# The last mixture of experts: rows loaded ahead, each block's results scattered to their final places by GpSimd, three routing groups instead of five

**Profiler page.** How to read it: one execution, slowest core, us unless ns; L and a number is a source line. 1 busy time by engine, 2 the same in 40 slices (tenths; PEclk the granted TensorE clock), 3 DMA queues, 4 the chain that set the end, 5 groups by cost and what they waited for, 6 DMA issues and landing times. The chain is left out here.

```text
span 2791.1 us, 49540 instructions
## 1 busy us (share of the span) xinstructions
PE 2333.4 (84%) x18069; PEld 1552.7 (56%) x18069; DVE 1790.1 (64%) x4431; ACT 1527.0 (55%) x2803; POOL 631.4 (23%) x727
## 2 busy tenths in 40 slices
PE   6978999998999877698798789999999986655555
PEld 5745666766666544576566655555555555433333
DVE  6857767664434288575676989999999975300002
ACT  4535666674333266444344589999999972211111
POOL 2214433332221133331331321111111112300004
PEclk9989999999999999899999989999999998755667
DMA  3121111112100210210102346676766650100013
GB/s 146 42 84 38 39 51 52 54 35 86 57 27 12 77 53 23 76 41 19 46 25 68 114 143 117 120 123 111 126 121 119 113 114 30 61 30 30 31 32 100
DMA packets 350767, 194.36 MB, mean 70 GB/s; under 512 B 267824, under 2 KB 344384, under 8 KB 349504
## 3 DMA queue, kind: packets, MB, share of 16 engines
q1 hardware_dynamic: 347456, 182.80, 27.0%
q0 software_dynamic: 3072, 8.39, 0.9%
HBM read 76.44 MB, written 50.20 MB: 45 GB/s over the span
## 5 line engine op out<-in xcount | busy, mean ns | idle before, releaser
L3397 DVE CUSTOM_DVE_ANT_0 arena<-psum,attend_zero,queries_step 128x1024 f32<-128x1024 f32 x512 | 621.8, 1280 | 11.2 <-PE psum L3446 10.8
L3371 ACT ACTIVATE attend_ex<-arena,attend_mx 128x2048 uint16<-128x2048 f32 x256 | 522.2, 2040 | 7.2 <-issue 3.5
L3446 PE MATMUL psum<-keys_turned,queries_ahead 96*128 96x512 bf16 x1024 | 315.7, 390 | 41.9 <-DVE attend_mx L3397 25.0
L3471 PEld LDWEIGHTS psum<-values,attend_pw 128*128 128x128 f16 x4096 | 177.8, 96 | 122.8 <-issue 5.6
L3349 POOL TENSOR_SCALAR attend_mx<-attend_mx 128x1 f32<-128x1 f32 x256 | 73.9, 289 | 569.3 <-DVE attend_mx L3397 569.3
L3462 PE MATMUL psum<-keys_turned,ident_b 96*128 96x512 bf16 x510 | 194.5, 381 | 0.0
L3471 PE MATMUL psum<-values,attend_pw 128*128 128x16 f16 x4096 | 178.5, 170 | 0.2 <-DVE attend_pw L3418 0.2
L3456 PE MATMUL psum<-ident_b,attend_ex 128*128 128x128 bf16 x2128 | 165.5, 221 | 3.9 <-ACT attend_pw L3376 1.9
L1987 DVE TENSOR_TENSOR moe_bh<-moe_bsg,psum 128x176 f32<-128x176 f32 x39 | 13.2, 338 | 238.6 <-ACT moe_bsg L1841 238.6
L3376 ACT COPY attend_pw<-psum 128x512 f32<-128x512 f32 x263 | 159.5, 610 | 12.0 <-PE psum L3456 12.0
L3456 PEld LDWEIGHTS psum<-ident_b,attend_ex 128*128 128x128 bf16 x2128 | 141.9, 98 | 41.0 <-ACT attend_ex L3371 7.4
(11 more groups left out here) (536 smaller groups left out, 5259.3 us busy)
## 6 DMA issues: line engine op xcount, KB each, us to landing
spread_rows<-zeros SPq DMA_DIRECT2D x17, 1024.0 KB, 4.7
arena<-in_moe SPq DMA_DIRECT2D x1, 6344.0 KB, 20.9
residual<-stored_rows SPq DMA_DIRECT2D x48, 128.0 KB, 1.7
queries_turned<-queries_rows SPq DMA_DIRECT2D x16, 384.0 KB, 3.3
queries_ahead<-queries_turned SPq DMA_DIRECT2D x16, 384.0 KB, 4.1
arena<-in_gqa SPq DMA_DIRECT2D x1, 5440.0 KB, 16.9
moe_rows<-spread_rows SPq DMA_DIRECT2D x39, 128.0 KB, 2.0
spread_rows<-moe_yk SPq DMA_DIRECT2D x39, 128.0 KB, 1.7
```

The source lines that it names most:

```text
L3371: nc.scalar.activation(ex[:, u % ER:u % ER + 2], kept[:, u % KR:u % KR + 2], ACT.Exp, bias=mx[:, t % 2, h, 2:3], scale=-1.0, accum_out=sum ...
L3397: nc.vector.tensor_tensor_reduce(kept[:, u % KR], S[:, u % 2], zero[:].to_broadcast([P, UK]), steps[:, t, h:h + 1], 3.0e38, ALU.add, ALU.m ...
L3446: last = nc.tensor.matmul(S[:, u % 2, b * 512:(b + 1) * 512], qt[:, t % 2, h * P:(h + 1) * P], KT[:, c:c + 4, h // 2], start=True, stop=True)
L3471: last = nc.tensor.matmul(O[:, h * HD:(h + 1) * HD], pT[u % ER][:, c], V[:, kc, h * HD:(h + 1) * HD], start=kc == 0, stop=kc == B - 1)
```

**Starting point.**

| what | value |
|---|---|
| time, median of 3 runs | 2786.05 us (2783.5 to 2789.41) |
| the profiled execution: its time, its span | 2792.81 us, 2791.1 us |
| mean granted TensorE clock | 0.917 |
| blocks of the last mixture | about 2423 to 2735 us of the span |
| TensorE busy in 2500 to 2600 us | 58.45 us of 100 |
| tail after the blocks | about 2735 to 2791 us |

**Task.**

```python
def _L3_ffn_ref(hidden_states, gate_w, expert_gate, expert_up, expert_down, shared_gate, shared_up, shared_down):
    # H = 256, I = 176, E = 8, TOP_K = 2, N_SHARED = 2
    x = hidden_states.reshape(-1, hdim)
    probs = jax.nn.softmax(x @ gate_w.T, axis=-1)
    routing_weights, selected = jax.lax.top_k(probs, TOP_K)
    routing_weights = routing_weights / (routing_weights.sum(axis=-1, keepdims=True) + 1e-20)
    combine = jnp.sum(jax.nn.one_hot(selected, E, dtype=routing_weights.dtype) * routing_weights[..., None], axis=1)
    out = jax.nn.silu(x @ shared_gate.T) * (x @ shared_up.T) @ shared_down.T
    g = jnp.einsum('nh,eih->nei', x, expert_gate)
    u = jnp.einsum('nh,eih->nei', x, expert_up)
    y = jnp.einsum('nei,ehi->neh', jax.nn.silu(g) * u, expert_down)
    out = out + jnp.einsum('neh,ne->nh', y, combine)

x = x + _L3_xattn_ref(_layernorm(x), ctx_2048, ...)
x = x + _L3_ffn_ref(_layernorm(x), ...)
```

**Patch.** Each row of the table gets two more words: the final place of its result (token, and first or second choice) and its routing weight, so a row is 258 words and is scattered from a copy of the token's row made by ScalarE for the second choice. Rows that no token takes keep an out-of-range place from the clearing. A block's results are multiplied by the weight while they leave PSUM and GpSimd scatters them by an indirect transfer to a second table in DRAM, ordered by choice and token; out-of-range rows are dropped. SyncE then only loads: eight row buffers instead of four, and in the tail one plain load of both rows for each token tile in place of two gathers. The routing runs in three groups (6, 6 and 4 tiles) instead of five; the running count by tile becomes one sum per group, with more small matmuls on TensorE. In the front, residual and placement move ahead of the norm, and the shared expert's down product moves behind the next projection; the block table is computed after the ninth tile's shared product.

```diff
 ROWS_SPREAD = (E * B + E) * P
+RW = D + 2
+TAKEN = 2 * B * P
 W_MOE3 = dict(wp=DC * D, bp=D, gate=DC * E, sgu=DC * 2 * ISH, sd=3 * D, ex=E * XW)
...
     STRIDE = B * P
-    GROUPS = [(0, 4), (4, 8), (8, 12), (12, 14), (14, 16)]
+    GROUPS = [(0, 6), (6, 12), (12, B)]
     SHARED_CHUNKS = [(0, P), (P, P), (2 * P, ISH - 2 * P)]
-    RR_, YR = 4, 4
-    front_shared = NI
+    RR_, YR = 8, 4
     blocks_at = 11
...
         sm = sb("sm", [P, 2, PAIR])
-        tok = sb("tok", [P, B, D])
+        rowed = sb("rowed", [P, B, 2, RW])
+        tok = rowed[:, :, 0, 0:D]
         tokT = sb("tokT", [P, B, DC, P])
...
         at_i = sb("at_i", [P, 2, B], mybir.dt.int32)
-        wt = sb("wt", [P, 2, B])
+        wt = rowed[:, :, :, D + 1].rearrange("p t c -> p c t")
         be = sb("be", [P, 6, E])
...
         yk = sb("yk", [P, YR, D])
-        yg = sb("yg", [P, 4, 2, D])
+        yg = spare[:, 0:8 * D].rearrange("p (t c d) -> p t c d", t=4, c=2)
         acc = sb("acc", [P, 2, D])
...
                 if n >= RR_:
-                    sp.wait_ge(s["rows_turned"], n - RR_ + 1)
+                    sp.wait_ge(s[f"kept_stored{n % YR}"], (n - RR_) // YR * 16 + 16)
                 at = sp.value_load(bi[0:1, 1, n:n + 1], min_val=0, max_val=ROWS_SPREAD - P)
                 sp.dma_start(rows[:, n % RR_], spread[bass.ds(at, P)]).then_inc(s[f"rows_loaded{n % RR_}"], 16)
-                return at
-
-            def keep(n, at):
-                sp.wait_ge(s["block_kept"], n + 1)
-                sp.dma_start(spread[bass.ds(at, P)], yk[:, n % YR]).then_inc(s[f"kept_stored{n % YR}"], 16)
+
+            def collect(t):
+                if t >= 4:
+                    sp.wait_ge(s["y"], t - 3)
+                both = taken[0:TAKEN].rearrange("(c t p) d -> t p c d", c=2, p=P)
+                sp.dma_start(yg[:, t % 4], both[t]).then_inc(s[f"gathered{t % 4}"], 16)
 
...
             sp.wait_ge(s["scattered"], 2 * B * 16)
-            place = {}
-            for n in range(NB + 3):
-                if n < NB:
-                    place[n] = load_rows(n)
-                if n >= 3:
-                    keep(n - 3, place[n - 3])
+            for n in range(NB):
+                load_rows(n)
+            for r in range(YR):
+                sp.wait_ge(s[f"kept_stored{r}"], (NB - r + YR - 1) // YR * 16)
+            for t in range(4):
+                collect(t)
             for t in range(B):
+                if t + 4 < B:
+                    collect(t + 4)
                 store(t)
...
                 pool.wait_ge(s["placed"], g + 1)
+                pool.wait_ge(s["weights"], g + 1)
                 for t in range(*GROUPS[g]):
-                    pool.wait_ge(s["tok"], t // PAIR + 1)
+                    pool.wait_ge(s["copied"], t // PAIR + 1)
                     for c in range(2):
                         nc.gpsimd.indirect_dma_start(out=spread[:, :], out_offset=bass.IndirectOffsetOnAxis(ap=at_i[:, c, t:t + 1], axis=0),
-                                                     in_=tok[:, t], in_offset=None).then_inc(s["scattered"], 16)
-
-            def gather(t):
-                if t >= 4:
-                    pool.wait_ge(s["y"], t - 3)
-                for c in range(2):
-                    nc.gpsimd.indirect_dma_start(out=yg[:, t % 4, c], out_offset=None, in_=spread[:, :],
-                                                 in_offset=bass.IndirectOffsetOnAxis(ap=at_i[:, c, t:t + 1], axis=0)).then_inc(s[f"gathered{t % 4}"], 16)
+                                                     in_=rowed[:, t, c], in_offset=None).then_inc(s["scattered"], 16)
+
+            def send_back(n):
+                pool.wait_ge(s["block_kept"], n + 1)
+                nc.gpsimd.indirect_dma_start(out=taken[:, :], out_offset=bass.IndirectOffsetOnAxis(ap=rows[:, n % RR_, D:D + 1].bitcast(mybir.dt.int32), axis=0),
+                                             in_=yk[:, n % YR], in_offset=None, bounds_check=TAKEN - 1, oob_is_err=False).then_inc(s[f"kept_stored{n % YR}"], 16)
 
             bias(0)
+            nc.gpsimd.iota(rowed[:, :, :, D].bitcast(mybir.dt.int32), pattern=[[P, B], [B * P, 2]], base=0, channel_multiplier=1)
             nc.gpsimd.memset(every[:], 1.0).then_inc(s["bounds"], 1)
...
                     scatter(g)
-            for r in range(4):
-                pool.wait_ge(s[f"kept_stored{r}"], (NB - r + YR - 1) // YR * 16)
-            for t in range(B):
-                gather(t)
+            for n in range(NB):
+                send_back(n)
 
...
                     turned_tok(i - 1)
+                    second_rows(i - 1)
                     if i < NI:
...
                         chained(nc.vector.scalar_tensor_tensor(rest, pick[:, 0, a:b], -2.0, prob, ALU.mult, ALU.add))
-                chained(nc.vector.tensor_tensor(sel[:, a:b], pick[:, 0, a:b], pick[:, 1, a:b], ALU.add))
-                for t in range(a, b):
-                    chained(nc.vector.tensor_tensor(cum[:, t + 1], cum[:, t], sel[:, t], ALU.add))
-                nc.vector.memset(k["scratch"][:, 2:3], 0.0).then_inc(s["chosen"], 1)
+                nc.vector.tensor_tensor(sel[:, a:b], pick[:, 0, a:b], pick[:, 1, a:b], ALU.add).then_inc(s["chosen"], 1)
+                dve.wait_ge(s["chosen"], g + 1)
+                chained(nc.vector.tensor_reduce(rs[:, 5, 0:E], sel[:, a:b].rearrange("p t e -> p e t"), X, ALU.add))
+                nc.vector.tensor_tensor(cum[:, g + 1], cum[:, g], rs[:, 5, 0:E], ALU.add).then_inc(s["counted"], 1)
                 chained(nc.vector.scalar_tensor_tensor(rs[:, 6, a:b], rs[:, 3, a:b], 1e-20, rs[:, 4, a:b], ALU.add, ALU.add))
                 chained(nc.vector.reciprocal(rs[:, 7, a:b], rs[:, 6, a:b]))
-                chained(nc.vector.tensor_tensor(wt[:, :, a:b], rs[:, 3:5, a:b], rs[:, 7, a:b].unsqueeze(1).to_broadcast([P, 2, m]), ALU.mult))
+                nc.vector.tensor_tensor(wt[:, :, a:b], rs[:, 3:5, a:b], rs[:, 7, a:b].unsqueeze(1).to_broadcast([P, 2, m]), ALU.mult).then_inc(s["weights"], 1)
 
...
                     dve.wait_ge(s[f"kept_stored{n % YR}"], n // YR * 16)
-                nc.vector.tensor_copy(yk[:, n % YR], YB).then_inc(s["block_kept"], 1)
+                nc.vector.tensor_scalar(yk[:, n % YR], YB, rows[:, n % RR_, D + 1:RW], None, ALU.mult).then_inc(s["block_kept"], 1)
 
...
                         dve.wait_ge(s["y"], t - 1)
-                    nc.vector.scalar_tensor_tensor(acc[:, t % 2], yg[:, t % 4, 0], wt[:, 0, t:t + 1], xk[:, t], ALU.mult, ALU.add).then_inc(s["first_added"], 1)
+                    nc.vector.tensor_tensor(acc[:, t % 2], yg[:, t % 4, 0], xk[:, t], ALU.add).then_inc(s["first_added"], 1)
                 for t in ts:
...
                         dve.wait_ge(s[f"stored{t % 4}"], t // 4 * 16)
-                    nc.vector.scalar_tensor_tensor(y[:, t % 4], yg[:, t % 4, 1], wt[:, 1, t:t + 1], acc[:, t % 2], ALU.mult, ALU.add).then_inc(s["y"], 1)
+                    nc.vector.tensor_tensor(y[:, t % 4], yg[:, t % 4, 1], acc[:, t % 2], ALU.add).then_inc(s["y"], 1)
 
             dve.wait_ge(s["tables"], 1)
-            for i in range(NI + 1):
-                if i < NI:
-                    if i < front_shared and i >= 1:
-                        shared_product(i - 1)
-                    stats(i)
+            for i in range(NI):
+                if i >= 1:
+                    shared_product(i - 1)
+                stats(i)
+                if i >= 2:
+                    residual(i - 2)
+                    for g in group_after(i - 2):
+                        place(g)
                 if i >= 1:
...
                         shift(g)
-                if i < NI:
-                    norm(i)
-                if i >= 2:
-                    residual(i - 2)
-                    for g in group_after(i - 2):
-                        place(g)
-                if i == NI:
-                    shared_product(i - 1)
+                norm(i)
                 if i >= 1:
...
                         choose(g)
-            residual(front_shared - 1)
-            for g in group_after(NI - 1):
-                place(g)
-            blocks()
-            for t in range(front_shared, blocks_at):
+            residual(NI - 2)
+            keep_logits(NI - 1)
+            last = len(GROUPS) - 1
+            shift(last)
+            choose(last)
+            shared_product(NI - 1)
+            place(last)
+            for t in range(NI, blocks_at):
                 shared_product(t)
-                if t > front_shared:
-                    residual(t - 1)
+                residual(t - 1)
+                if t == NI:
+                    blocks()
             residual(blocks_at - 1)
...
                     pe.wait_ge(s["place"], 3 * g - 1)
+                if g >= 1:
+                    pe.wait_ge(s["counted"], g)
                 for t in range(a, b):
                     nc.tensor.matmul(PLACE[:, t], before[:], sel[:, t], start=True, stop=False)
```

(70 more changed lines are left out.)

**Estimate beforehand.** The prediction saw the last mixture's blocks bound by TensorE waiting for loads queued behind stores; 2786 - 190 (blocks) - 15 (tail) - 5 (front) = 2576 us. It forecast 2578 us, range 2545 to 2645.

**Effect.** The kernel now needs 7.9% less time.

The changed kernel took 2567.41 us (median of 4 runs, 2566.15 to 2568.11) against 2786.51 us before; the ratio is 0.9213, with a 95% interval of 0.9197 to 0.9229. The profiled execution took 2568.11 us, its span is 2566.4 us, and the mean granted clock rose from 0.917 to 0.954.

The account below looks back on a forecast made before the run.

Parts of the forecast that it names:

- The main cause: Last mixture's 39 blocks: TensorE waits once per block for a load queued behind an earlier block's store, 8 to 9 us per block.
- The clock as a second loss: Blocks: idle TensorE gets clock 0.59, 1.00 when dense; if it stayed half, about 5.3 us per block, time near 2665.
- Time per block: Blocks: 2.75 us from row transpose to down product's end at full clock; 39 make 107 us, estimated 120 with stalls.
- The stalls taken over from the old tail: Blocks: stalls like those late in the tail raise the estimate from 107 to 120 us.
- Row buffers and GpSimd's speed: Blocks: GpSimd's 0.95 us transfers plus 0.30 between fit 2.75 us; a buffer's store and load, 7 us, fit four blocks, 11 us.
- The tail: Tail after the blocks: 32 gathers become 16 plain loads, 15 us less of 56.
- The front: Front of the mixture: three routing groups and the moved shared down product give perhaps 5 us, less four more scatters.
- the rest stays the same: Stages ahead of the last mixture: the sum from 2786 us gives them no term.
- the gain in the blocks: Last mixture's 39 blocks: about 190 us saved of 312.
- The prediction's slow case: Blocks: scattered stores with discarded rows hold GpSimd beyond 9 us per block; about 2810 us, chance of slower 0.03.

**Why the prediction was right, and where its terms were off.**

**The main cause.** The kernel went from 2786.51 to 2567.41 us, and 208 us of that lie in the 39 blocks (311.7 to 103.3 us). Before, the row load of each block was queued on SyncE behind the store of an earlier block, and that store waited for the block's result; so TensorE waited for nearly every load, 125 us in 34 blocks, and because it idled its granted clock was 0.59 to 0.63 (1.00 is 2.4 GHz). Both losses come from that order alone. The old kernel with its stores put just two places later in SyncE's sequence took 2575.89 us instead of 2788.76 us (its median beside that run), with a granted clock of 1.00 in the blocks, and the changed kernel with one wait put back, which holds each load until the block four places earlier is copied out, took 2759.04 us instead of 2567.41 us. The prediction named this wait, and it was right in that.

**The clock as a second loss.** The prediction took the slow products (2.35 us for gate and up, at a clock of 0.59) as a consequence of the idling that would go with it. It did: 1.19 us at 1.00 after the change. That the idling was the cause, and not the load's presence, is shown by the old kernel with dummy matmuls in the wait: the load stayed in the chain, the clock was 1.00, a block took 6.43 us, all blocks 237.2 us instead of 311.7, and the whole 2711.96 us. Some 75 us of the 208 gained in the blocks are therefore clock. The Trainium skill, "TensorE: Matmul & The Clock Gate", section "HAM oscillation — how this bites in real kernels", describes a matmul kernel that waits for a load at each tile and starts each tile at the slow clock; this case's trace agrees, with 0.59 in the waiting blocks and 2.35 us for the gate and up that follow each load.

**Time per block: mis-sized.** The prediction took 2.75 us per block, from a row transpose to the end of the down product behind it, and 13 us more for stalls: 120 us. Measured were 2.49 us per block and 103.3 us in all. Start to end counts the last matmul's pipelined end; the next transpose starts 0.17 us before it, so start to start is the right length. The stalls taken over from the old tail did not come in the blocks. 39 rounds of 2.49 are 97 us; the other 6 lie in the first rounds, where the clock was 0.66 for 9.6 us, and in the last, where the steps that lag behind run out.

**Row buffers and GpSimd's speed.** The prediction held that a store and a load fit into the turn of a buffer, and that GpSimd keeps up. Both held: GpSimd needed 0.98 us per block of 2.49, and a load was issued 4.4 us ahead of its use. For store and load the prediction took 7 us out of 2.1 and about 4, which add up to 6; measured were 4.1 us from the start of a block's scatter (2512.94) to the issue of the load that waits for it (2517.08), and 2.1 us for the load. But this half of the change was not needed for the blocks: the old four buffers and SyncE's stores gave 102.8 us once the order was changed.

**The tail: 15 us forecast, 20.7 us between the two traces.** The old kernel's 32 gathers took 0.95 us each and 0.30 between them, on one engine; sixteen plain loads took their place. With the gathers put back into the changed kernel the tail took 54.2 us instead of 35.7 and the whole 2581.48 us, so this term is real, some 14 us by the medians. The 20.7 are too many: two other runs of the old kernel, with edits in the blocks alone, had tails of 50.7 and 50.4 us, so that some 15 us are the gathers'. The rest goes with 8.6 us in the chain of the old kernel's traced tail that the profile puts down to another core or an unknown queue; what that was stays open. The Trainium skill, "DMA: Bandwidth & Descriptors", section "Issuing engine by pattern", gives simple loads to the Sync engine and indirect ones to GpSimd, and calls the issue by Sync generally faster; the tails of 35.7 us against 54.2 agree with that, but the number and the size of the transfers changed with the engine. Scattering the results to their places when they are written is what made the last reads simple.

**The front: 5 us forecast, a gain not shown.** Between the two traces it is 8.6 us (135.1 to 126.5). But in the two other runs of the old kernel, whose front is the old one too, it took 127.9 and 125.6 us: the new front is not seen to be faster, and the 135.1 us belong to the one trace, with 3.0 us in one piece of its chain put down to another core or an unknown queue. So three groups and the moved down product were credited with 5 us that no run shows. At its end GpSimd's scatters stand in a row, from 2397.7 to 2422.7 us, and the first load waits for the last of them; TensorE then waits 2.78 us for that load.

**The step that failed: the rest stays the same.** The sum took the earlier stages as untouched. In the trace of the changed kernel the last mixture starts at 2300.9 us, in that of the old one at 2287.9. This loss of 13 us and the gain in the blocks, 18 us larger than forecast, partly cancel, so that it is in part luck that the total came so near (2578 us forecast, 2567.41 measured). The zeroing of the table, which writes 8 KB more in each of its 17 transfers, is not where it arises: from its beginning to its end (240 to 690 us) the shift stays at about 2.0 us. Nor does all of the loss belong to the change as such: with one wait more the changed kernel's last mixture started at 2294.3 us, and with the gathers put back at 2294.7. What makes it was not tried and stays open.

**The other side.** The prediction's slow case was that scattered stores with dropped rows hold GpSimd beyond 9 us per block. They took 0.98 us, dropped rows and all.

**What to carry to other kernels.**

An engine's sequence is a queue: a load that stands behind a store waits for what the store waits for. Before buffers and engines are added, look whether the store can come a few places later; here that gave 213 us, and the whole redesign 219 us. The intervals of the two ratios overlap (0.9223 to 0.9262, and 0.9197 to 0.9229); by the traces the redesign gained 15 us more in the tail and began its last mixture 9 us later. Where TensorE waits a few microseconds in every round, price the slow clock too: here it was a third of the loss, 75 of 208 us. And where a stage that the edit leaves alone gets faster too, take its time from more than one trace before it is credited to anything: here front and tail of the same code differed by 7 to 10 and by 6 us.

**What the runs showed of the hardware that was not expected.**

- Stages that no edit touches lie at other times in each trace. The first projection of the last mixture started at 2287.9 us in the old kernel, and at 2289.6, 2291.9, 2294.3, 2294.7 and 2300.9 us in the five others. Between old and changed kernel the shift grows along the span (2.0 us at 626 us, 4.8 at 938, 8.3 at 1290, 12.6 at 2275) and was flat only from 240 to 690 us. A difference of half a per cent between two such kernels needs its stage named before it is believed.
- Idle rounds cost more than their idle time: 14 unused matmuls of 512 columns per block, from the fifth on, made the old kernel 2.7% faster (ratio 0.973, 0.9714 to 0.9746), with a granted clock of 1.00 instead of 0.59 in the blocks.
